# Alternating quantisation and convolution chunk by chunk instead of eight by eight

## The diff under test

In the loop over a group of eight chunks, conv chunk k of the next window is now emitted right after quant chunk k of this window, where it used to come after all eight quant chunks. The matmuls of L902 for the group are still emitted after both. No instruction is added or removed. The last window has no conv chunks.

```diff
         for ks in octets:
             for k in ks:
                 emit_quant_chunk(w, k, s2_ok, dbg_ok, hq_cnt)
-            if w + 1 < nW:
-                for hc in ks:
-                    emit_conv_chunk(w + 1, hc)
+                if w + 1 < nW:
+                    emit_conv_chunk(w + 1, k)
             emit_mm4_block(w, 0, ks, hq_cnt, mm4_done)
```

## The computation

```python
# layer 0, after attention and the first layer norm (x: 16 x 2048 x 1024)
h = bit_linear(x, w1)                 # int8-valued x, ternary w1: 1024 -> 4096
h = depthwise_conv1d(h, conv_w, conv_b)   # 3 taps along the sequence, per channel
h = silu(h)
y = bit_linear(h, w2)                 # act_quant(h): scale = 127 / max|h| over 4096
x = layernorm(x + y)
# act_quant(x) = clip(round(x * scale), -128, 127) / scale
```

## Baseline

| what | before |
|---|---|
| time, median of 2 runs | 4664.89 us (4618.74 to 4711.05) |
| profiled execution: time, span | 4673.0 us, 4671.4 us |
| spans of the 8 cores | 4610.0 to 4671.4 us |
| busy share PE, DVE, ACT, POOL | 56%, 47%, 33%, 11% |
| granted TensorE clock, core 1 | 0.734 |
| one window of phase B, L824 to L824 (3111.00 to 3278.09) | 167.1 us |
| mean of one L890 and one L887 | 510 ns, 510 ns |
| the 8 matmuls of one conv chunk at 3199.28 | 1.06 us |
| one L816, one L812 at 3235.42 | 7005 ns, 3.63 us |
| one L884 when nothing is on GpSimd (3210.20) | 0.29 us |

### One profiled run, no edit

The page is one execution under the profiler, slowest core; times in us unless marked ns, Lnnn a source line. Parts: engine busy times, 40 slices in busy tenths (PEclk is TensorE's granted clock), DMA queues, the critical chain, the costliest instruction groups (busy, mean ns, idle before and its releaser), DMA issues.

```text
span 4671.4 us, 53047 instructions; the slowest of 8 cores (4610.0 to 4671.4 us)
## 1 busy us (share of the span) xinstructions
PE 2604.6 (56%) x14308; PEld 1459.0 (31%) x14308; DVE 2191.4 (47%) x4767; ACT 1545.6 (33%) x2798; POOL 532.4 (11%) x817
## 2 busy tenths in 40 slices
PE   3467677777777767534545444444454445444454
PEld 2233344444444434322223222222222222222231
DVE  2354554444445555335445445444444444544454
ACT  0111111111111111135446345444543634544453
POOL 1111100000000000011111111111111111111110
PEclk9777887778878888866666666776676666666667
DMA  6633222222222222230000000000000000000000
GB/s 103 141 97 97 88 68 63 60 60 61 60 60 61 60 60 74 68 112 1 23 23 1 23 23 1 23 23 10 14 23 23 1 23 23 9 15 23 23 1 32
DMA packets 174248, 204.92 MB, mean 44 GB/s; under 512 B 111456, under 2 KB 127872, under 8 KB 172928
## 3 DMA queue, kind: packets, MB, share of 16 engines
q1 hardware_dynamic: 144752, 117.61, 8.4%
q0 software_dynamic: 29200, 83.90, 7.0%
HBM read 159.52 MB, written 58.74 MB: 47 GB/s over the span
## 4 chain that ended last, share of the span: by engine, by line
DVE 31%; PE 30%; ACT 17%; issue 10%; DMA 7%; another core or an unknown queue 2%; DVEq 2%; ACTq 1%; POOL 1%; SPq 0%; POOLq 0%
PE pA L556 11%; PE pA L902 7%; ACT ca L782 6%; PE pB L493 6%; DVE mg L816 5%; DVE ca L794 5%; DVE htr L776 4%; ACT i32tr L887 3%; DVE hc_buf L881 3%; ACT hq_sb L890 3%; ACT hc_buf L812 2%; DVE hc_buf L884 2%; DMA wtmp<-w 2%; DVEq L86 2%
## 5 line engine op out<-in xcount | busy, mean ns | idle before, releaser
L766 PE MATMUL pB<-yqTw,W1T 128*128 128x258 bf16 x2048 | 380.1, 355 | 802.7 <-DVE htr L776 802.4
L493 PE MATMUL pB<-xT_sb,KT 128*128 128x256 bf16 x4096 | 612.5, 301 | 157.4 <-ACT g_sb L502 156.4
L902 PE MATMUL pA<-W2T,hq_sb 128*128 128x512 bf16 x2048 | 498.6, 402 | 285.2 <-DVE y_win L913 261.5
L801 POOL TENSOR_TENSOR hc_buf<-ca 128x256 f32<-128x256 f32 x512 | 374.1, 731 | 2322.3 <-DVE ca L794 2269.0
L794 DVE SCALAR_TENSOR_TENSOR ca<-htr,cwb_sb,ca 128x256 f32<-128x256 f32 x512 | 248.1, 485 | 619.2 <-ACT ca L782 619.2
L766 PEld LDWEIGHTS pB<-yqTw,W1T 128*128 128x128 bf16 x2048 | 238.9, 122 | 938.5 <-issue 858.7
L556 PE MATMUL pA<-V_sb,g_sb 128*128 128x512 bf16 x2048 | 504.4, 414 | 0.0
L493 PEld LDWEIGHTS pB<-xT_sb,KT 128*128 128x128 bf16 x4096 | 399.1, 106 | 282.5 <-issue 176.5
L782 ACT ACTIVATE ca<-htr,cwb_sb 128x256 f32<-128x256 f32 x512 | 307.8, 601 | 413.4 <-DVE htr L776 411.2
L502 ACT ACTIVATE g_sb<-pB 128x256 bf16<-128x256 f32 x512 | 195.6, 385 | 688.9 <-PE pB L493 684.5
L887 ACT ACTIVATE i32tr<-hc_buf,cqc 128x256 int32<-128x256 f32 x512 | 261.3, 510 | 485.9 <-DVE hc_buf L884 444.3
(11 more groups left out here) (112 smaller groups left out, 2054.2 us busy)
## 6 DMA issues: line engine op xcount, KB each, us to landing
wtmp<-w POOLq DMA_DIRECT2D x256, 256.0 KB, 3.1
x_sb<-x SPq DMA_DIRECT2D x16, 1024.0 KB, 7.9
y_sc<-y_sb SPq DMA_DIRECT2D x16, 1024.0 KB, 5.3
y_win<-y_sc SPq DMA_DIRECT2D x32, 512.0 KB, 3.3
out<-y_win SPq DMA_DIRECT2D x32, 512.0 KB, 2.8
kbt<-k POOLq DMA_DIRECT2D x32, 256.0 KB, 4.0
V_sb<-v POOLq DMA_DIRECT2D x1, 8192.0 KB, 56.4
yqT_sc<-yqT_sb SPq DMA_DIRECT2D x32, 256.0 KB, 2.6
```

Source lines behind the costliest of these rows:

```text
L493: O("tensor", lambda t, ss=ss, j=j, lo=lo, hi=hi: t.matmul(pB[:, lo:hi], KT[:, j * S + 128 * ss: j * S + 128 * (ss + 1)], xT_sb[:, j * TA: ...
L766: r = t.matmul(mp[:, lo:hi], W1T[:, j * H + 128 * hc: j * H + 128 * (hc + 1)], yqTw[wb][:, j * (TW + 2):(j + 1) * (TW + 2)], start=(j == 0 ...
L801: O("gpsimd", lambda g, hc=hc: g.tensor_tensor(hc_buf[:, hc * TW:(hc + 1) * TW], ca[hc % 2][:], ca3[hc % 2][:], ALU.add), W(c2_ok, c3_ok, ...
L902: O("tensor", lambda t, c=c, n=n, k=k, is_stop=is_stop: t.matmul(pA[:, 512 * n:512 * n + dw], hq_sb[:, k * TW + 128 * c: k * TW + 128 * (c ...
```

## A guess before measuring

The prediction took the in-order VectorE-ScalarE ping-pong, with neither engine full, to bound the window loop. From about 4645 us, 324 us for the serial trip and 45 us for octet boundaries gave 5014 us; predicted 5010 us, range 4880 to 5100 us.

## Timing with the edit

Run time went up by 7.4%.

| | before | changed |
|---|---|---|
| time, median | 4632.68 us (10 runs, 4618.74 to 4711.05) | 4976.54 us (11 runs, 4957.4 to 5070.48) |
| ratio | | 1.0739, 95% interval 1.0692 to 1.0786 |
| one window, mean of the 15 starts of L824 | (4595.0 - 2117.2) / 15 = 165.2 us | (4879.7 - 2070.4) / 15 = 187.3 us |
| one half window, L816 to L816 | 3239.21 - 3175.71 = 63.50 us | 3348.18 - 3273.96 = 74.22 us |
| one group of eight chunk pairs, L881 to L881 | 25.59 us | 29.17 us |

The change made the kernel 7.4% slower. The two profiled executions differ by only 284.7 us in span, since the slowest core of the one before entered phase B late (its first L824, the operation that opens a window, at 2117.2 us, for 2070.4 us after); the windows are the fair comparison: 15 x 22.1 = 331 us of the 344 us between the medians.

A forecast was written before the change was run, and what follows sets the result against it.

The forecast's parts named there:

- what the prediction named: Window loop: the VectorE-ScalarE ping-pong in program order sets the time; one serial loop now passes through quant and conv work.
- a slow L884: Quantisation on VectorE: L884 at 0.63 us beside GpSimd's L801, once per octet before, now at nearly every chunk.
- 1.5 us lost twice per window: Octet boundaries: L902 and next conv matmuls precede the next L776, costing some 1.5 us at two boundaries, 45 us in all.
- The trip: Serial loop per chunk, L881 to next L881: 3.87 us, 31.0 us an octet, 5.4 us more than before, 324 us in all.
- about 0.6 us each: Time in the trip given to each of ScalarE's L887 and L890, with their gaps.
- The boundary: L902's 3.62 us plus about 1 us of matmuls, against about 3.9 us minus 0.7 us of slack in the loop.
- The starting point: Time of the kernel before the change, taken as about 4645 us.
- The strongest other end: Slow L884 does not recur, TensorE's queue absorbs the boundary: loop 3.5 us, 28.3 us an octet, 4807 us, still slower.
- a time below the kernel before: ScalarE's work overlaps with VectorE's across chunks, near 2.3 us per chunk, about 4250 us; chance of faster 0.03.

## Afterwards

### Why the prediction was right, and where its sum was off

The kernel got slower by 7.4% (ratio 1.0739) at 4976.5 us, against the forecast of 5010 us in a range of 4880 to 5100 us. The main cause is what the prediction named: with a conv chunk emitted behind every quant chunk, VectorE and ScalarE, each executing in program order, hand the work back and forth once per chunk pair, and neither runs ahead. Whatever one of them does late then lengthens every trip. A pair takes 3.67 us in place of 25.59 / 8 = 3.20 us, and 0.33 us of that difference (the pair takes 3.34 us once GpSimd's sum is out of the way) is one operation, L884, held up on the trip by GpSimd. With the same alternation, but the quantisation's operations placed inside the conv chunk so that neither engine waits for the other, a pair takes 2.29 us and the kernel 4359.7 us (ratio to before 0.9407): alternating as such does not make the loss.

What the 22.1 us more per window (165.2 to 187.3 us) consist of was measured term by term; the three terms add up to 21.8 us:

- **L884 beside GpSimd's L801, 9.7 us, the largest.** The prediction said that a slow L884 (VectorE, quantisation) of 0.63 us, seen once in a group of eight, would strike at nearly every chunk. It did: it started under a running L801 450 times in 512, for 30 before, and its mean went from 314 to 591 ns. With GpSimd's sum L801 moved behind L884 alone, it was 294 ns, the window 9.7 us shorter, the kernel 4839.0 us. The section on who interferes with whom in the Trainium skill's page "SBUF — State Buffer" says that VectorE and GpSimd share one pair of SBUF ports under an exclusive lock, that a `tensor_scalar` such as L884 can take that pair, and that whichever instruction is issued first keeps it while the other blocks. The trace agrees: L884 starts at 3284.98 while L801 (3284.61, 0.84 us) runs, and takes 0.63 us, against 0.29 us when alone.
- **L902 at the group boundary, 7.3 us.** The 16 matmuls of L902 wait for the group's last quant chunk, which now comes at the group's end, and the next conv chunk's matmuls stand behind them. The prediction had 1.5 us lost twice per window; the trace has 7.10 - 3.67 = 3.43 us. With L902 moved four chunks later alone, the window was 7.3 us shorter and the kernel 4857.9 us. This term does not come from the serial trip: with the quantisation's operations placed inside the conv chunk, where no engine waits, the stall was 4.8 us.
- **The serial trip alone, 4.8 us.** With both moves the window takes 170.0 us and the kernel 4702.4 and 4704.9 us: 72 us stay in 15 windows. The kernel before was already serial inside its conv chunks (L782 every 1.94 us), and only its quant chunks were pipelined; that is why this term is small by itself. Its larger effect is that it puts L884's delay on the path.

Three terms of the sum were mis-sized:

- The trip, forecast at 3.87 us, was 3.67 us. The step that failed took "about 0.6 us each" for L887 and L890 (ScalarE's two operations of a quant chunk) on the way to L782, its first of the conv chunk. L890 waits for L887 and starts 0.60 us after it. L782 does not wait for L890's result, only for its turn: it starts 0.41 us after L890 (3286.36 to 3286.77), before the 0.51 us of L890's row are over. The trace of the kernel before had that distance too (L890 at 3193.11, L782 at 3193.53). A group takes 29.17 us for the forecast 31.0, so 60 groups add 60 x 3.58 = 215 us for 324.
- The boundary was forecast from the 3.62 us that L902 took before. Its 16 matmuls now took 5.21 us: TensorE had idled 13.68 us before them, and the granted clock was 0.51, the lower level of 1.2 GHz, in their first 3.3 us, for 1.00 in the whole block before. That is 1.6 of the 1.9 us that the forecast missed; the rest is a smaller slack than it took. Thirty boundaries make 103 us for the forecast 45 ("more where the clock is low"). The slower matmuls matter only where the path waits for them: moved four chunks later they still took 5.20 us, and the stall was gone.
- The starting point, 4645 us, was 12 us too high.

The first error was too large by 109 us, the second too small by 58 us; they partly cancelled, 215 + 103 = 318 us for the forecast 369. That 5010 us came within 1% of the measured time is in part the luck of this cancelling. The windows give 331 us and the medians 344 us; the remaining 13 to 26 us lie in what the experiments don't resolve.

The strongest other end named was that the slow L884 would not recur and the boundary would cost nothing (4807 us). With both taken away by experiment the kernel took 4702.4 and 4704.9 us; that forecast, too, had the trip 0.2 us too long (3.54 us for 3.34). It also said that a time below the kernel before needed ScalarE's work to overlap with VectorE's across chunks, near 2.3 us per chunk, and put the time at about 4250 us. The order that does this takes 2.29 us per chunk and 4359.7 us: the stall of 4.8 us at thirty boundaries, 144 us, stays in it.

### What to carry to other kernels

When two in-order engines share several chains of work, write down each engine's program order and walk once around the loop: if each engine waits once per trip for what it just handed to the other, interleaving more finely does not shorten the loop (3.34 us a pair for 3.20 here, with both side costs removed), and every delay on it then counts. Interleave inside the dependence (put the other chain's operations where an engine would wait), and not after it. Then look at what newly lands on that loop: an operation that GpSimd slows, or a TensorE block that stands ahead of the loop's next matmuls, costs nothing until the loop passes through it.

### What the runs showed of the hardware that was not expected

- VectorE is not slowed beside GpSimd by some share, it is held until GpSimd's instruction ends. In the changed kernel all 450 executions of L884 that start under a running L801 end 0.15 us after it, whether they started early or late in it; here L801 came later than usual and L884 took 0.79 us:

```profile
3303.24 0.72 POOL L801 TENSOR_TENSOR hc_buf<-ca 128x256 f32<-128x256 f32 x1 [3.11 <-DVE hc_buf L881]
3303.32 0.79 DVE L884 TENSOR_SCALAR hc_buf<-hc_buf 128x256 f32<-128x256 f32 x1
```

- Not only the operation with one SBUF input is held up beside GpSimd: in the kernel with the quantisation inside the conv chunk it is the two-input product (0.64 us for 0.42 us) that starts at 3026.44 and again at 3028.70 under the running sum (3028.33, 0.73 us), and all 405 such products end 0.28 us after the sum. L776, which reads PSUM and one SBUF tile, is not held: in the kernel with the sum moved behind L884 it started at 3544.09 under a sum running since 3544.04 and kept its 0.43 us. The cost moved to another operation and did not vanish; it took nothing from the time there, as ScalarE had no wait in that group and sets its 2.29 us.
- The mean granted clock did not order the times. The kernel with the quantisation inside the conv chunk, the fastest, has 0.771 to 0.778 by core and the one before 0.732 to 0.750; but the changed kernel, the slowest, has 0.721 to 0.724, and the one with L902 moved, which is faster than it, 0.695 to 0.715.
